# Self-attention maxima read from 32-row tiles, second-half maxima in single banks, norms without fillers

## The diff under test

The zero-padded copy `qm` goes, with its memset and its semaphore; each maximum multiplies the 32 partitions of its head's slot in `part` directly. In the second half each tile's two halves of 512 keys have a bank and a reduction each, into `half`, and after the last tile the smaller of the two (negated) halves is taken. In the norms the matmuls that nobody reads, and their bank, go.

```diff
 norm_transpose:
-        unread = st.ps("unread", [P, 512])
...
-                    keep_going(c, pe, unread[:], 16)
                     for pr in range(PAIRS):
                         pe.wait_ge(s["ready"], pr + 1)
                         if pr >= 4:
                             pe.wait_ge(s["copied"], pr - 3)
-                        keep_going(c, pe, unread[:], 1)
 self_attention:
-        qm = st.sb("qm", [P, HC, S], BF16)
+        half = st.sb("half", [P, 2, ST // 2, HC, 1])
...
-                pool.memset(qm[:], 0.0)
...
 (TensorE)
                             for h in range(LH):
-                                last = pe.matmul(ps[:, bank + h, :], qm[:, hd, t * P:(t + 1) * P], part[:, 0, 1, h * 512:(h + 1) * 512],
-                                                 start=True, stop=True)
+                                last = pe.matmul(ps[:, bank + h, :], part[slot(hd), 0, 0, t * P:(t + 1) * P],
+                                                 part[slot(hd), 0, 1, h * 512:(h + 1) * 512], start=True, stop=True)
...
                         pe.wait_ge(s["p1"], it * nU + (nU - 1))
-                        pe.wait_ge(s["qm"], it * LH + 1)
...
                         def second_maxima(n):
 
-                            pe.wait_ge(s["mx_done"], it * (2 * MH) + (MH + n))
-                            maxima(MH + n, 6)
+                            hd, t = n % HC, ST // 2 + n // HC
+                            for h in range(LH):
+                                if n >= 1:
+                                    pe.wait_ge(s["half_done"], it * (LH * MH) + (LH * n + h - 1))
+                                pe.matmul(ps[:, 6 + h, :], part[slot(hd), 0, 0, t * P:(t + 1) * P],
+                                          part[slot(hd), 0, 1, h * 512:(h + 1) * 512], start=True, stop=True).then_inc(s["half_mm"], 1)
...
                             if n == 0:
-                                pe.wait_ge(s["qm"], it * LH + 2)
+                                pe.wait_ge(s["p1"], it * nU + nU)
 (VectorE)
-                        def single_out(h):
-
-                            dve.wait_ge(s["p1"], it * nU + (nU - 1 + h))
-                            for hd in range(HC):
-                                last = dve.tensor_copy(qm[slot(hd), hd, h * 512:(h + 1) * 512], part[slot(hd), 0, 0, h * 512:(h + 1) * 512])
-                            last.then_inc(s["qm"], 1)
-
-                        single_out(0)
+                        def half_maxima(n):
+
+                            for h in range(LH):
+                                dve.wait_ge(s["half_mm"], it * (LH * MH) + (LH * n + h + 1))
+                                dve.tensor_reduce(half[:, h, n // HC, n % HC, :], ps[:, 6 + h, :], AX.X, ALU.max,
+                                                  negate=True).then_inc(s["half_done"], 1)
+
                         for m in range(MH):
                             maximum(m, 2 * (m % 2))
                         place_maxima(0)
-                        single_out(1)
...
                             if n < MH:
-                                maximum(MH + n, 6)
+                                half_maxima(n)
                             if n == MH - 1:
+                                dve.drain()
+                                dve.tensor_tensor(negmax[:, ST // 2:ST], half[:, 0], half[:, 1], ALU.min)
                                 place_maxima(1)
```

More of the change, by code:

```diff
@@ L367, in self_attention @@
         names = ("w_in", "c_in", "x_ready", "init", "proj", "rot", "sum", "v_mm", "v_ready",
-                 "mx_mm", "mx_done", "nm", "p1", "rest", "p2", "p3", "qm", "stack", "stacked", "sc", "ex", "dg", "pv", "oT_ready", "o_T", "o_done", "pv_used")
+                 "mx_mm", "mx_done", "nm", "p1", "rest", "p2", "p3", "half_mm", "half_done", "stack", "stacked", "sc", "ex", "dg", "pv", "oT_ready", "o_T", "o_done", "pv_used")
         s = {n: st.sem(n, primed=n in ("v_mm", "o_done",)) for n in names}
@@ L503, in _ @@
                         pe.wait_ge(s["p1"], it * nU + (nU - 1))
-                        pe.wait_ge(s["qm"], it * LH + 1)
                         for m in range(MH):
                             if m >= 2:
-                                pe.wait_ge(s["mx_done"], it * (2 * MH) + (m - 1))
+                                pe.wait_ge(s["mx_done"], it * MH + (m - 1))
                             if m == 1:
@@ L675, in maximum @@
                         def maximum(m, bank):
-                            dve.wait_ge(s["mx_mm"], it * (2 * MH) + (m + 1))
+                            dve.wait_ge(s["mx_mm"], it * MH + (m + 1))
                             dve.tensor_reduce(negmax[:, m // HC, m % HC, :], ps[:, bank:bank + 2, :],
```

## The computation

```python
x = x + _L0_attn_ref(_layernorm(x, axis=-1), ...)      # causal, with rotary embedding
...
# in _L3_xattn_ref, on normed x
q, k, v = (_split_heads(c) for c in jnp.split(qkv, 3, axis=-1))
scale = 1.0 / jnp.sqrt(jnp.float32(DH))                # DH = 16
dots = jnp.einsum('bhqd,bhkd->bhqk', q, k) * scale
p = jax.nn.softmax(dots, axis=-1)                      # subtracts the row maximum
h_main = jnp.einsum('bhqk,bhkd->bhqd', p, v)
```

## Baseline

| what | value |
|---|---|
| median of 3 runs | 6717.82 us (6716.52 to 6726.07) |
| the profiled execution, its own time | 6722.84 us |
| its span in the profile | 6721.1 us |
| PE busy | 5229.7 us (78%) |
| DVE busy | 3609.0 us (54%) |
| ACT busy | 2128.0 us (32%) |
| mean granted TensorE clock | 0.911 |
| maximum reductions, layer 0 attention (256) | 304.2 us, 1219 ns each |
| maximum reductions, layer 3 attention (256) | 304.3 us, 1220 ns each |
| maxima matmuls, layer 0 and layer 3 (512 each) | 171.9 us and 167.5 us |

### Profiler output for the unedited kernel

How to read it: one execution, slowest core, us unless ns; L and a number is a source line. 1 busy time by engine, 2 the same in 40 slices (tenths; PEclk the granted TensorE clock), 3 DMA queues, 4 the chain that set the end, 5 groups by cost and what they waited for, 6 DMA issues and landing times. The chain is left out here.

```text
span 6721.1 us, 72352 instructions
## 1 busy us (share of the span) xinstructions
PE 5229.7 (78%) x24464; PEld 3070.2 (46%) x24464; DVE 3609.0 (54%) x5841; ACT 2128.0 (32%) x3091; POOL 1015.4 (15%) x762
## 2 busy tenths in 40 slices
PE   6777877857784487679877878788787778787999
PEld 3333332234453233245566666676664333244665
DVE  4656648833336749755555555555544555553112
ACT  3444448910621310022222222222213444531111
POOL 2110100012001124352211111111101111032001
PEclk8999989978996799899988999899899999998999
DMA  1000000031000000000000000000000000001220
GB/s 36 7 4 7 4 7 1 0 119 51 6 5 15 23 17 0 6 9 31 0 11 5 5 5 1 5 5 5 5 13 13 4 4 2 2 11 66 99 90 19
DMA packets 79859, 120.42 MB, mean 18 GB/s; under 512 B 13310, under 2 KB 61770, under 8 KB 78344
## 3 DMA queue, kind: packets, MB, share of 16 engines
q1 hardware_dynamic: 75016, 108.86, 4.8%
q0 software_dynamic: 4608, 8.44, 0.4%
HBM read 101.77 MB, written 19.66 MB: 18 GB/s over the span
## 5 line engine op out<-in xcount | busy, mean ns | idle before, releaser
L677 DVE TENSOR_REDUCE l3x_s_negmax<-l3x_s_ps 128x1 f32<-128x1024 f32 x256 | 304.3, 1220 | 129.7 <-PE l3x_s_ps L482 129.6
L1085 PE MATMUL l0x_rho<-l0x_z,l0x_sel 128*77 128x512 f32 x616 | 302.7, 615 | 75.5 <-DVE l0x_z L1049 67.7
L677 DVE TENSOR_REDUCE l0a_negmax<-l0a_ps 128x1 f32<-128x1024 f32 x256 | 304.2, 1219 | 91.7 <-PE l0a_ps L482 90.3
L1020 ACT ACTIVATE l0x_h<-l0x_feT,l0x_txb 128x1024 f32 x308 | 330.8, 1138 | 20.8 <-DVE l0x_z L1049 19.2
L647 ACT ACTIVATE l3x_s_pt<-l3x_s_ps 128x1024 f32<-128x1024 f32 x256 | 247.2, 1023 | 129.8 <-PE l3x_s_ps L542 129.4
L2866 PE MATMUL l3a_p_ps<-l3a_wsb,xT 128*128 128x512 f32 x512 | 239.6, 632 | 47.6 <-issue 39.5
L482 PE MATMUL l0a_ps<-l0a_part,l0a_qm 128*128 128x512 bf16 x512 | 171.9, 421 | 128.0 <-DVE l0a_negmax L677 75.0
L482 PE MATMUL l3x_s_ps<-l3x_s_part,l3x_s_qm 128*128 128x512 bf16 x512 | 167.5, 411 | 114.9 <-DVE l3x_s_negmax L677 63.3
L3077 POOL TENSOR_TENSOR l3a_i_Lm<-l3a_i_LT,l3a_masks 128x512 f32<-128x512 f32 x96 | 125.5, 1307 | 724.9 <-PE l3a_i_ps L2999 370.2
L2335 DVE TENSOR_TENSOR_SCAN l2a_r_M<-l2a_r_dl,l2a_r_kv 128x1024 f32<-128x1024 f32 x64 | 213.7, 3339 | 5.8
L1085 PEld LDWEIGHTS l0x_rho<-l0x_z,l0x_sel 128*77 128x77 f32 x616 | 79.7, 149 | 297.3 <-DVE l0x_z L1049 207.8
(11 more groups left out here) (891 smaller groups left out, 11920.4 us busy)
## 6 DMA issues: line engine op xcount, KB each, us to landing
l0f_w<-in_l0f_W SPq DMA_DIRECT2D x16, 512.0 KB, 8.8
l3f_w<-in_l3f_g SPq DMA_DIRECT2D x8, 1024.0 KB, 5.0
l3f_w<-in_l3f_u SPq DMA_DIRECT2D x8, 1024.0 KB, 7.1
l3f_w<-in_l3f_d SPq DMA_DIRECT2D x8, 1024.0 KB, 5.9
l3a_wsb<-in_l3a_w SPq DMA_DIRECT2D x9, 512.0 KB, 3.6
l0a_w<-in_l0a_wqk SPq DMA_DIRECT2D x8, 512.0 KB, 3.5
l0f_e_xr<-rows_in SPq DMA_DIRECT2D x5, 512.0 KB, 4.8
rows_out<-l0f_e_er SPq DMA_DIRECT2D x5, 512.0 KB, 3.2
```

Of the source, the lines that this page charges most:

```text
L677: dve.tensor_reduce(negmax[:, m // HC, m % HC, :], ps[:, bank:bank + 2, :], AX.XY, ALU.max, negate=True).then_inc(s["mx_done"], 1)
L1020: last = act.activation(h[:, t % 2, k, :], feT[:, k, bass.ds(bi * S, S)], ACT.Tanh, bias=txb[:, k, bass.ds(bi * S2 + t, 1)])
L1085: last = pe.matmul(rho[0:S2, hf, :], sel[:, S2 - 1 - t:2 * S2 - 1 - t], z[:, t % 2, hf * 512:(hf + 1) * 512], start=(t == 0), stop=(t == S ...
```

## Expected

The prediction took the maxima to set the pace in the sixteen iterations of both self-attentions. Its terms summed to 150 us faster, less 15 to 20 us for lost clock: 6585 us, range 6535 to 6655.

## Measured

Slower: a run takes 3.0% more time than it did.

The changed kernel takes 6925.67 us (median of 4 runs, 6918.71 to 6929.89) where the kernel before takes 6721.22 us beside it: a ratio of 1.0303, 95% interval 1.0285 to 1.0321. It is 3% slower, by 204 us.

The account below looks back on a forecast made before the run.

Parts of the forecast that it names:

- the term for the clock: Deduction from the 150 us sum: 15 to 20 us for clock lost in sparse stretches.
- the rival that came true: First-half maxima: 32-row matmuls may count as less activity; each tile costs 1 us more, 256 us, so 6820 us; chance 0.07.
- The lead-in: Before each iteration's first maximum: deleting the query copy and its wait saves about 4.9 us, 78 us over sixteen.
- The second half: Second-half maxima: two single banks let matmuls run under reductions, saving about 50 us in the last layer, 30 in the first.
- The last tiles of a second half in layer 0: First layer's other eight tiles: gain as in the last layer, more where the clock had fallen to 0.57.
- The norms: Without fillers, norms and the starts behind them run at the lower level more often: charged 10 us; VectorE and ScalarE pace.
- The memset: Clearing the padded tiles, 3.51 us heading a GpSimd chain TensorE waits for, goes twice: 7 us saved.

## Review

### Why the prediction was wrong

**The main cause.** Forecast were 6585 us, 6535 to 6655, with 0.88 on faster; measured were 6925.67 us. The maxima matmuls that read 32 rows instead of 128 let TensorE's clock fall from the full level (2.4 GHz) to the lower one (1.2 GHz) while the engine was busy almost without a gap, and the maxima, until then paced by VectorE (in the second halves by VectorE and TensorE in turn), became bound by a TensorE at half speed. With this narrowing alone in the kernel before, everything else untouched, the time was 7112.75 us against 6725.48 us, 387 us more, and the clock in a first half fell from 0.92 to 0.50. With everything of the change except the narrowing, the time was 6622.46 us, 103 us less than before.

**The step that failed** is the term for the clock. The sum took off only "15 to 20 us for clock lost in sparse stretches" and let the maxima keep the full level; the narrowing alone cost 387 us. The prediction named the rival that came true ("matmuls reading 32 rows instead of 128 may count as less activity") and priced it at 256 us lost against 150 gained, 6820 us, but gave it 0.07. No row it had could weigh that: in the two self-attentions of the kernel before no matmul reads fewer than 115 rows. So the 0.07 was a guess.

The rival's price was off in both of its parts. It took 1 us more for each first-half tile, "as the first tiles do after the idle stretch". In the kernel before, the first tile takes 1.60 us (its reduction begins at 64.29 us, the next at 65.89) and the fifteen reductions behind it 17.24 us, 1.14 us from one to the next, so it is less than half a microsecond more:

```profile
65.89 17.24 DVE L677 TENSOR_REDUCE l0a_negmax<-l0a_ps 128x1 f32<-128x1024 f32 x15 [0.38 <-PE l0a_ps L482]
```

Measured were 0.53 us more a tile in the first halves of the changed kernel (136.3 us over 256 tiles) and 0.78 us with the narrowing alone (199 us). And it left out everything behind the first half: 37.3 us in the stacking and 143.0 us in the second halves of the changed kernel, 19 and 165 us with the narrowing alone.

The Trainium skill, "TensorE: Matmul & The Clock Gate", Part 1, says that the clock is set "based on how busy the PE has been recently". By instructions, TensorE was busy for 29.29 of 30.60 us in a first half of the changed kernel, and held 0.54; the kernel before, busy for 18.96 of 21.60 us, held 0.92. Here the measurement decides: the busy time of the profile doesn't tell the two apart; the rows read do, but for one second half of sixteen that held 1.00 with 32 rows.

**It isn't the matmul itself.** A pair of 32-row matmuls takes 0.60 us at the full level, as a pair of 128-row ones does. The same skill page, in "Why this matters for your kernels", says that a single matmul of 32 rows takes the time of one of 128, and the trace agrees. And with one 128-row matmul added behind every tile's maximum the changed kernel got faster, 6791.00 us: the second halves went from 641.5 us to 490.7 over the sixteen iterations, with the clock at 1.00 in layer 3. More work made it faster, so it was the clock.

**The lead-in, forecast 78 us, was right**: the stretch from the first rotation (or bias addition) to the first maximum fell from 224.0 to 139.8 us over the sixteen iterations, 84 us. It was real and was more than paid back.

**The second half, forecast 50 us in layer 3 and 30 us in layer 0, was right where the clock held.** In the kernel with everything but the narrowing it fell from 242.7 to 192.6 us in layer 3 and from 255.8 to 224.0 us in layer 0: 50 and 32 us. The last tiles of a second half in layer 0, where the clock had been 0.57, were read as a gain to come and were one: with 128 rows kept, the clock was 1.00 in all eight second halves there. In the changed kernel only one iteration of sixteen showed the gain.

**The norms, charged with 10 us, had the wrong sign.** With only the fillers (the matmuls that nobody reads) left out, the kernel before took 6704.03 us, ratio 0.9969 (0.9959 to 0.9979), 21 us less. The prediction took VectorE and ScalarE as the pace of the norms. But in their first pairs TensorE was at the lower level in spite of sixteen fillers (granted clock 0.50 in the norm ahead of the layer 3 attention), the filler stood ahead of the transposes in its queue, and a pair took 1.28 us; without it, 0.85 us. That the clock would be lower without them was right: the later pairs went at 0.65 us with fillers and stayed at 0.85 us without. It cost less than the fillers did.

**The memset, forecast 3.5 us twice, gave little in layer 0**: the first projection came at 40.84 us for 41.79, 0.95 us earlier, and 0.70 us of that was there when the norm ahead ended; the work behind the memset now waits 3.34 us for a transfer. In layer 3 it gave 2.8 us: from the first memset to the first projection 10.94 us for 13.77.

### What to carry to other kernels

Before you narrow a matmul's contraction to drop zero rows, ask what holds TensorE's clock in that stretch: at the full level the narrow one was no faster here, and the clock halved under a busy engine. Read the granted clock by stretch, not busy time, and where no row of the trace shows matmuls of the new height, try that one edit alone before adding up the rest. Here the changes that leave all 128 rows in place (single banks, no fillers ahead of short transposes) are worth 103 us, and the shorter lead-in has to be won without losing the rows.

### What the runs showed of the hardware that was not expected

- The clock fell in the midst of work: TensorE was busy for 9.70 of 9.70 us with projections, then for 4.56 of 4.80 us with 32-row and value matmuls, and from 61.6 us on it was at 0.51.
- Zero rows held the clock: in the kernel before 96 of the 128 rows of the query operand were zeros, and its first halves had between 0.88 and 0.94; with those rows left out and nothing else changed they had 0.50 to 0.52. Whether 128 rows without zeros hold it better was not tried.
- The same instructions ran at either level. Every second half of the changed kernel began at the full level: the clock had come back during the stacking, whose matmuls read 128 rows. In the first iteration of layer 3 it stayed at 1.00 (the half took 24.6 us); in the seven after it, it fell a few microseconds in (41.1 us). The first and the third iteration, the end of the stacking and then the second half:

```profile
5243.30:5248.30 5.00, 4.22 (x32) 2.79 (x30) 0.00 (x0) 2.99 (x5) 0.00 (x0) 1.00 0.26 72
5248.30:5273.00 24.70, 23.95 (x124) 6.37 (x126) 20.75 (x34) 15.50 (x16) 0.00 (x0) 1.00 0.00 1
...
5451.50:5455.70 4.20, 3.42 (x28) 2.26 (x26) 0.00 (x0) 2.39 (x4) 0.00 (x0) 1.00 0.18 51
5455.70:5458.30 2.60, 2.08 (x8) 0.58 (x7) 2.36 (x4) 1.82 (x2) 0.00 (x0) 1.00 0.00 0
5458.40:5496.80 38.40, 38.23 (x111) 6.34 (x115) 18.34 (x30) 13.58 (x15) 0.00 (x0) 0.50 0.00 0
```

  In the kernel with extra matmuls, first halves of layer 3 with the same instructions took 23.0 us at 1.00 or 32 to 34.5 us near 0.6. What decides between the two was not tried.
- Nor was it tried how many rows between 32 and 128 are enough. The stacking matmuls read 128 rows and ran at the lower level too once the clock was down (three in 1.53 us for 0.81).
